# Two row tiles at a time through the low-rank path: column halves for the first factor, row halves for the second

## The diff under test

Row tiles are handled in pairs (a, b). `z2` of a pair is one run of 32 matmuls: tile a goes to output partitions 0 to 63, tile b to 64 to 127, each accumulated over all 16 blocks. `z3` takes the 64 partitions of one tile only, against the matching half of `wcm16`, and alternates between the tiles; it runs in two stages, output columns 0 to 1023 of both tiles and later 1024 to 2047 of both, with each tile's half in its own half of `zps`. The count of matmuls stays. `xT` has four buffers where it had three, the moments and row maximum of tile 2 and the rounding of tile 1 move into the prologue, the multiplication by `D_vec` becomes a step of its own (`dterm`), and the order on every engine is set by pair. In the diff, `zcount(c, h)` is the count of `p_z3` and `a_zs` at which half h of tile c is done.

```diff
 M32 = float(1.5 * 2.0 ** 23)
 M16 = 1536.0
 NU = 6
-NX = 3
+NX = 4
 SR = 8
 NS = 4
...
         st = lambda c, k, n=1: stats[:, c % SR, k:k + n]
+        zcount = lambda c, h: 4 * (c // 2) + 2 * h + c % 2 + 1
         @block.sync
         def _(sync):
             def uload(c):
...
             transpose(1)
             uload(2)
             uload(3)
-            for c in range(C):
-                if c + 4 < C:
-                    if c == 0:
-                        sync.wait_ge(p_wt, NT)
-                    if c == 1:
-                        sync.wait_ge(a_wq, NT)
-                    uload(c + 4)
-                if c + 2 < C:
-                    transpose(c + 2)
+            sync.wait_ge(p_wt, NT)
+            sync.wait_ge(a_wq, NT)
+            for a in range(0, C - 2, 2):
+                if a + 4 < C:
+                    uload(a + 4)
+                transpose(a + 2)
+                transpose(a + 3)
+                if a + 5 < C:
+                    uload(a + 5)
             for i in range(NU):
                 sync.wait_ge(o_st[(C - NU + i) % NU], ring(C - NU + i, NU))
...
                 scalar.activation(out=xn[:, c % 2, :], in_=v16[:, c % 2, :], func=ACT.Identity,
                                   scale=st(c, XS)).then_inc(a_xn, 1)
-            def z2evict(c):
-                scalar.wait_ge(p_z2, 2 * c + 2)
-                if c >= 2:
-                    scalar.wait_ge(p_z3, 2 * (c - 2) + 2)
-                scalar.activation(out=z2sb[:, c % 2, :], in_=zps[:, 0:128] if c else ffnps[:, 1024:1152],
+            def z2evict(p):
+                scalar.wait_ge(p_z2, 2 * p + 2)
+                if p >= 2:
+                    scalar.wait_ge(p_z3, 4 * (p - 2) + 4)
+                scalar.activation(out=z2sb[:, p % 2, :], in_=zps[:, 0:128] if p else ffnps[:, 1024:1152],
                                   func=ACT.Identity).then_inc(a_z2, 1)
-            def zevict(c):
+            def zevict(c, h):
                 if c >= 2:
                     scalar.wait_ge(d_out, c - 1)
-                for h in range(2):
-                    scalar.wait_ge(p_z3, 2 * c + h + 1)
-                    scalar.activation(out=zs[:, c % 2, h * 1024:(h + 1) * 1024],
-                                      in_=zps[:, h * 1024:(h + 1) * 1024], func=ACT.Identity,
-                                      scale=st(c, XS)).then_inc(a_zs, 1)
+                scalar.wait_ge(p_z3, zcount(c, h))
+                scalar.activation(out=zs[:, c % 2, h * 1024:(h + 1) * 1024],
+                                  in_=zps[:, (c % 2) * 1024:(c % 2 + 1) * 1024], func=ACT.Identity,
+                                  scale=st(c, XS)).then_inc(a_zs, 1)
             def silu(c):
                 scalar.wait_ge(d_y, 2 * c + 2)
...
                     moments(0)
                 if oc == 5:
                     moments(1)
+                if oc == 12:
+                    moments(2)
                 quant(oc)
                 if oc >= 1:
                     wevict(oc - 1)
...
                     z2evict(0)
             wevict(NT - 1)
             xnorm(0)
-            for c in range(C):
-                zevict(c)
-                if c >= 1:
-                    silu(c - 1)
-                if c + 2 < C:
-                    moments(c + 2)
-                if c + 1 < C:
-                    xnorm(c + 1)
-                    z2evict(c + 1)
+            xnorm(1)
+            for a in range(0, C, 2):
+                zevict(a, 0)
+                if a >= 1:
+                    silu(a - 1)
+                if a + 3 < C:
+                    moments(a + 3)
+                zevict(a + 1, 0)
+                if a + 4 < C:
+                    moments(a + 4)
+                zevict(a, 1)
+                silu(a)
+                zevict(a + 1, 1)
+                if a + 2 < C:
+                    xnorm(a + 2)
+                    z2evict(a // 2 + 1)
+                    xnorm(a + 3)
             silu(C - 1)
         @block.vector
...
                                      op1=ALU.mult).then_inc(d_v, 1)
             def rnd(c):
-                vector.wait_ge(p_z2, 2 * c + 2)
+                vector.wait_ge(p_z2, 2 * (c // 2) + 2)
                 sl = xT[:, c % NX, :, :].rearrange("p a b -> p (a b)")
                 vector.tensor_scalar(out=sl, in0=sl, scalar1=M32, scalar2=M32, op0=ALU.add,
                                      op1=ALU.subtract).then_inc(d_rnd, 1)
...
                                             in1=brep[:, h * 1024:(h + 1) * 1024],
                                             op0=ALU.mult, op1=ALU.add).then_inc(d_y, 1)
-            def ssum(c):
+            def dterm(c):
                 vector.wait_ge(a_xn, c + 1)
                 vector.tensor_mul(out=xn[:, c % 2, :], in0=xn[:, c % 2, :],
                                   in1=drep[:]).then_inc(d_t, 1)
+            def ssum(c):
                 vector.wait_ge(d_t, c + 1)
-                vector.wait_ge(a_zs, 2 * c + 2)
+                vector.wait_ge(a_zs, zcount(c, 1))
                 vector.tensor_add(out=zs[:, c % 2, :], in0=zs[:, c % 2, :],
                                   in1=xn[:, c % 2, :]).then_inc(d_s, 1)
...
                     scaled(1)
                 if oc == 9:
                     rnd(0)
+                    rnd(1)
+                if oc == 13:
+                    rowmax(2)
             wback(NT - 1)
             wevict(NT - 2)
             wevict(NT - 1)
-            for c in range(C):
-                if c >= 1:
-                    yhalf(c - 1, 1)
-                ssum(c)
-                if c >= 1:
-                    gate(c - 1)
-                yhalf(c, 0)
-                if c + 2 < C:
-                    rowmax(c + 2)
-                if c + 1 < C:
-                    rnd(c + 1)
-                if c + 2 < C:
-                    scaled(c + 2)
+            for a in range(0, C, 2):
+                b = a + 1
+                if a >= 1:
+                    yhalf(a - 1, 1)
+                if a + 2 < C:
+                    scaled(a + 2)
+                if a >= 1:
+                    gate(a - 1)
+                yhalf(a, 0)
+                if b + 2 < C:
+                    rowmax(b + 2)
+                dterm(a)
+                if b + 2 < C:
+                    scaled(b + 2)
+                yhalf(a, 1)
+                ssum(a)
+                dterm(b)
+                gate(a)
+                yhalf(b, 0)
+                if a + 2 < C:
+                    rnd(a + 2)
+                    rnd(b + 2)
+                ssum(b)
+                if a + 4 < C:
+                    rowmax(a + 4)
             yhalf(C - 1, 1)
             gate(C - 1)
...
                     if t == NT - 1:
                         mm.then_inc(p_wt, 1)
-            def z2(c):
-                tensor.wait_ge(x_tr[c % NX], ring(c, NX))
-                if c >= 1:
-                    tensor.wait_ge(a_zs, 2 * (c - 1) + 2)
+            def z2(p):
+                for c in (2 * p, 2 * p + 1):
+                    tensor.wait_ge(x_tr[c % NX], ring(c, NX))
+                if p >= 1:
+                    tensor.wait_ge(a_zs, 4 * (p - 1) + 4)
                 for t in range(NT):
-                    h = 64 * (t % 2)
-                    mm = tensor.matmul(zps[h:h + 64, 0:128] if c else ffnps[h:h + 64, 1024:1152],
-                                       wbr2[:, t, :], xT[:, c % NX, t, :],
-                                       start=(t < 2), stop=(t >= NT - 2))
-                    if t >= NT - 2:
-                        mm.then_inc(p_z2, 1)
-            def z3(c):
-                tensor.wait_ge(a_z2, c + 1)
-                if c >= 1:
-                    tensor.wait_ge(a_zs, 2 * (c - 1) + 2)
-                for og in range(4):
-                    mm = tensor.matmul(zps[:, og * 512:(og + 1) * 512], z2sb[:, c % 2, :],
-                                       wcm16[:, og * 512:(og + 1) * 512], start=True, stop=True)
-                    if og % 2 == 1:
-                        mm.then_inc(p_z3, 1)
+                    for k in range(2):
+                        h = 64 * k
+                        mm = tensor.matmul(zps[h:h + 64, 0:128] if p else ffnps[h:h + 64, 1024:1152],
+                                           wbr2[:, t, :], xT[:, (2 * p + k) % NX, t, :],
+                                           start=(t == 0), stop=(t == NT - 1))
+                        if t == NT - 1:
+                            mm.then_inc(p_z2, 1)
+            def z3(p, h):
+                if h == 0:
+                    tensor.wait_ge(a_z2, p + 1)
+                    if p >= 1:
+                        tensor.wait_ge(a_zs, 4 * (p - 1) + 4)
+                else:
+                    tensor.wait_ge(a_zs, 4 * p + 2)
+                for j in range(2):
+                    og = 2 * h + j
+                    for k in range(2):
+                        r = 64 * k
+                        mm = tensor.matmul(zps[:, (2 * k + j) * 512:(2 * k + j + 1) * 512],
```

(39 more changed lines are left out.)

## What the kernel has to compute

```python
# u: (8, 4096, 2048); rank 64, state 256
xn = layernorm(u)                                   # over the last axis
st = butterfly(xn @ W_b_rank @ W_b_state, A)        # 8 levels of 2x2 factors
s  = st @ W_c_rank @ W_c_model + D_vec * xn
w_q, w_scale = round(weight / w_scale), max|weight| per row / 127     # int8
x_q, x_scale = round(xn / x_scale),     max|xn|     per row / 127     # int8
g  = silu((x_q @ w_q.T) * x_scale * w_scale + bias)
out = u + s * g
```

## The kernel as it stood

| | |
|---|---|
| time, median of 3 (lowest to highest) | 623.61 us (623.17 to 624.56) |
| profiled execution: time, span of its slowest core | 623.77 us, 622.2 us |
| busy: TensorE, VectorE, ScalarE, GpSimd | 539.9, 489.3, 376.7, 63.1 us |
| chain that ended last, by engine | PE 83%, DVE 8%, DMA 3%, issue 3%, ACT 2% |
| of it `ffn` L506, `z3` L495, `z2` L484 | 72%, 4%, 3% |
| moments on ScalarE, two passes (L210, L213) | 1909 and 2005 ns |

### Its profile

One profiled execution on the slowest core, in us unless ns is written; L12 is line 12 of the kernel. 1 busy time (PEld: TensorE's weight loads), 2 busy tenths in 40 slices (PEclk: granted clock), 3 DMA queues, 4 the chain that ended last, 5 costly groups with the idle time before them and its releaser, 6 DMA issues.

```text
span 622.2 us, 8623 instructions; the slowest of 8 cores (619.2 to 622.2 us)
## 1 busy us (share of the span) xinstructions
PE 539.9 (87%) x3008; PEld 263.6 (42%) x3008; DVE 489.3 (79%) x534; ACT 376.7 (61%) x334; POOL 63.1 (10%) x89
## 2 busy tenths in 40 slices
PE   0327384599999999999999999999999999999990
PEld 0126353444444444444444444444444444444440
DVE  0677887678888888888888888888888888888653
ACT  0277667766666666666666666666666666666321
POOL 3011110001111111111111111111111111101000
PEclk9985567699999999999999999999999999999996
DMA  8838596146556565556556565555555555533411
GB/s 233 249 135 166 190 282 241 68 89 172 174 173 172 170 170 170 169 170 170 170 169 171 170 183 173 175 176 173 177 174 173 177 172 176 170 101 103 102 67 69
DMA packets 80764, 102.41 MB, mean 165 GB/s; under 512 B 70290, under 2 KB 70354, under 8 KB 70482
## 3 DMA queue, kind: packets, MB, share of 16 engines
q1 hardware_dynamic: 71168, 50.34, 32.7%
q0 software_dynamic: 7136, 50.87, 22.6%
q10 hardware_dynamic: 2418, 0.66, 0.5%
HBM read 52.05 MB, written 33.55 MB: 138 GB/s over the span
## 4 chain that ended last, share of the span: by engine, by line
PE 83%; DVE 8%; DMA 3%; issue 3%; ACT 2%; DVEq 0%; ACTq 0%; POOLq 0%
PE ffnps L506 72%; PE zps L495 4%; DVE wstat L318 4%; PE zps L484 3%; DMA wcrS<-Wcr 3%; PE tps L472 2%; DVE stats L340 1%; DVE wq L329 1%; DVE wT L335 1%; PE ffnps L527 1%; DVE ub L397 0%; ACT zs L235 0%; ACT wq L195 0%; ACT wT L200 0%; DVE wbsB L309 0%
## 5 line engine op out<-in xcount | busy, mean ns | idle before, releaser
L506 PE MATMUL ffnps<-wT,xT 128*128 128x512 f16 x2048 | 456.4, 381 | 0.0
L506 PEld LDWEIGHTS ffnps<-wT,xT 128*128 128x128 f16 x2048 | 199.1, 98 | 239.6 <-issue 5.1
L235 ACT ACTIVATE zs<-zps,stats 128x1024 f16<-128x1024 f32 x64 | 67.8, 1111 | 165.8 <-PE zps L495 165.8
L376 DVE SCALAR_TENSOR_TENSOR y<-ffnps,stats,brep 128x1024 f16<-128x1024 f32 x64 | 82.0, 1281 | 21.3 <-PE ffnps L506 21.2
L340 DVE TENSOR_REDUCE stats<-q 128x1 f32<-128x2048 f32 x32 | 72.9, 2277 | 8.9 <-ACT q L213 8.9
L397 DVE TENSOR_TENSOR ub<-zs,ub 128x2048 f32<-128x2048 f16 x32 | 73.4, 2293 | 3.7 <-DVE zs L394 0.5
L241 ACT ACTIVATE y<-y 128x2048 f16<-128x2048 f16 x32 | 61.1, 1908 | 11.7 <-DVE y L376 11.7
L213 ACT ACTIVATE q<-ub,stats 128x2048 f32<-128x2048 f32 x32 | 64.2, 2005 | 3.0
L220 ACT ACTIVATE xn<-v,stats 128x2048 f16<-128x2048 f16 x32 | 63.6, 1987 | 0.0
L210 ACT ACTIVATE q<-ub 128x2048 f32<-128x2048 f32 x32 | 61.1, 1909 | 0.1
L472 PE MATMUL tps<-ident,wq 128*128 128x128 f16 x256 | 28.1, 298 | 36.9 <-DVE wq L329 36.7
(11 more groups left out here) (64 smaller groups left out, 204.2 us busy)
## 6 DMA issues: line engine op xcount, KB each, us to landing
ub<-u SPq DMA_DIRECT2D x32, 1024.0 KB, 7.1
out<-ub POOLq DMA_DIRECT2D x32, 1024.0 KB, 4.2
stg<-Wff POOLq DMA_DIRECT2D x16, 1024.0 KB, 10.5
wbrS<-Wbr ACTq DMA_DIRECT2D x1, 512.0 KB, 26.8
wcm<-Wcm POOLq DMA_DIRECT2D x2, 256.0 KB, 17.9
xT<-v SPq DMA_TRANSPOSE x32, 4.5
wbsA<-Wbs ACTq DMA_DIRECT2D x1, 64.0 KB, 11.8
wcrS<-Wcr ACTq DMA_DIRECT2D x1, 64.0 KB, 18.1
```

The costliest lines, as they stand in the source:

```text
L235: scalar.activation(out=zs[:, c % 2, h * 1024:(h + 1) * 1024], in_=zps[:, h * 1024:(h + 1) * 1024], func=ACT.Identity, scale=st(c, XS)).th ...
L376: vector.scalar_tensor_tensor(out=y16[:, c % 2, h * 1024:(h + 1) * 1024], in0=ffnps[:, h * 1024:(h + 1) * 1024], scalar=st(c, XS), in1=bre ...
L506: mm = tensor.matmul(ffnps[:, og * 512:(og + 1) * 512], xT[:, c % NX, t, :], wT[:, t, og * 512:(og + 1) * 512], start=(t == 0), stop=(t == ...
```

## Forecast, written ahead of the run

The prediction took TensorE to bound the kernel from about 130 us on. From 623.6 us it took off 13 for the second factor and added 2 for the start: about 612 us, range 607 to 620.

## Timing with the edit

The edit hardly moved the run time (-0.43%).

The kernel after took 622.11 us in the median of eight runs beside 623.80 us before. In some executions several cores show a lower granted TensorE clock and the time is longer (here in three of the eight, of 644 to 719 us); the ratios and the ranges of times given from here on leave these out. The other five took 620.06 to 622.55 us; the ratio is 0.9957, with a 95% interval of 0.9943 to 0.9970, so the kernel after is faster by 0.4%. The profiled execution took 621.40 us, with a span of 619.8 us on its slowest core.

What follows compares the result with a forecast made beforehand.

Steps and rivals of the forecast that it cites:

- the 13 and 2 us of the sum: Whole kernel: 13 us gained by the second factor over 32 tiles, 2 us lost at the start, from 623.6 us.
- TensorE sets the time from about 130 us on: From about 130 us: TensorE, busy for all of 300 to 400 us, alone forms the chain, at 15.35 us a tile.
- The second factor on two row halves gains 9 to 14 us: Second factor in the loop: overlapping row halves cut 0.86 us a tile to 0.43 to 0.57, over 32 tiles.
- The factor of 1.5 that the prediction read for the column halves: First factor: 16 matmuls take 0.57 us instead of 0.86 in a row, so column halves already overlap by 1.5.
- The start costs 1 to 3 us: Prologue and first pair: tile 2's row maximum and moments, and evictions queued behind moments, cost 1 to 3 us.
- a late transpose in the steady state: Steady loop: tile b's transpose lands in 4.5 us, issued an estimated 8 us before `z2` needs it; no stall expected.
- The rival, that the row halves do not overlap and the start, with a late transpose or eviction per pair, costs some 3 us: Second factor and start: nothing gained, some 3 us lost, about 627 us; chance of slower 0.10.

## Afterwards

### Why the direction was right and the time too low

The prediction was 612 us, in a range of 607 to 620. The kernel after took 622.11 us; by the ratio it is 0.4% faster.

**The main cause.** The steady part gained about what was forecast, and the start took most of it back. On the slowest core, from the second factor of tile 2 to the end, the kernel took 463.71 us instead of 474.56, a gain of 10.85 us. It came to that point at 156.09 us instead of 147.64, a loss of 8.45 us: 4.83 from a later first factor in the prologue, 5.04 from longer weight blocks behind it, less 1.42 at the head of the loop. The difference of 2.4 us is what the span fell. Beside the 13 and 2 us of the sum, the gain was some 2 us short and the loss 6.5 us too large. With the statistics of tile 2 (its moments on ScalarE and its row maximum on VectorE) moved back from the prologue to the head of the loop, the time was 616.9 to 617.1 us; with, besides, the first pair's first factor split so that it does not wait for tile 1's transpose, it was 615.77 us.

**TensorE sets the time from about 130 us on: right only from 148 us.** From 157 to 600 us TensorE waits for no other engine and no transfer on any core; it is busy for all of 300 to 400 us, and VectorE's 85 us of work there hid behind it. From the third pair on no transpose or eviction held it up, as forecast. But on the slowest core the chain reaches the second pair's first factor, at 148.06 us, through tile 3's moments, row maximum and transpose, and on every core TensorE waited 1.4 to 2.3 us there for a transpose.

**The second factor on two row halves gains 9 to 14 us: the total was right, the way to it in part luck.** The sum took 13 us for this term; from the second factor of tile 2 to the end, 15 pairs, the gain was 10.6 us in the median of the cores. A pair of tiles fell from 30.70 to 30.03 us, which makes 10.0 of it. The prediction gave all of this to the second factor, at 0.29 to 0.43 us a tile, and left the first factor at its 0.57 us a tile. It did not count what the step from full-array to half-array matmuls and back costs. With the 0.10 us by which `ffn` takes longer ahead of matmuls on half the array (7.01 us for 32 of them and not 6.91), the second factor saved 0.44 us a pair, 0.22 a tile, less than the range; the first factor, one run of matmuls where there were two, saved 0.23 us a pair that the sum had at nothing. The halves themselves overlap fully: in the trace the second of two alternating matmuls starts under 0.01 us behind the first. So it is with the first factor's, of which two start every 0.056 us, where one alone, a quarter as long as an `ffn` matmul of 0.216 us, would take an estimated 0.054. The factor of 1.5 that the prediction read for the column halves was full overlap with the two steps on top.

That the gain needs the halves to work at once was shown by putting both tiles' matmuls on the same half, with order and waits unchanged: a stage (four matmuls of the second factor, two for each tile) took 0.97 us instead of 0.54, the steady part grew by 12.9 us, and the kernel took 632.83 us, longer than before the change. The Trainium skill (TensorEngine Tiling (Array Packing), Theoretical Speedup) gives up to twice the speed where the contraction needs no more than 64 rows; the trace agrees, with 0.97 / 0.54 = 1.8 between one half and two, and only 0.86 / 0.54 = 1.6 against the full array that it replaced.

**The start costs 1 to 3 us: wrong, and this is the step that failed.** It cost 8.45 us on the slowest core and 6.3 in the median of the eight. The prediction saw the row maximum of 2.3 us and the moments move into the prologue and the idle TensorE there, and treated that idle time as room. It was not room. The prologue quantizes and transposes the weight in 16 blocks, and in the late ones VectorE and ScalarE follow each other; TensorE's idle time there is its wait for them. The moments on ScalarE made VectorE wait 2.65 us, and the row maximum took 2.28 us of VectorE itself: two steps of 4.0 us became 6.9 and 6.4. Without the statistics there, the prologue behind the first factor went from 39.5 back to 34.3 us. With them moved to a block where ScalarE was idle, it was 37.2. Not all of that was loss: done at the head of the loop, the statistics lengthened the stretch up to tile 2 by 3.8 us, against 5.3 saved, since on ScalarE an eviction that TensorE needed stood behind them and TensorE waited 6.2 us for it. With the statistics moved and the wait for tile 1's transpose (below) removed, the start still lost 3.7 us in the median, above the 1 to 3 that the sum allowed.

**A wait that the sum did not have.** The pair's first factor needs the transposes of both tiles already in the prologue. Tile 1's landed 16.1 us after its issue on the slowest core, and TensorE waited 4.76 us for it, where it had waited 0.73 for something else before; that is 4.0 of the 4.83 us. On four of the eight cores it did not wait at all, but the slowest core sets the time. The prediction looked for a late transpose in the steady state, where 4.5 us was the median to land, and not in the prologue, where the weight is loading. It could be read from the trace before: there too tile 1's transpose took 15.9 us on the slowest core and landed at 87.6 us, 3.7 us behind the start of the first factor there. With the first factor split, its start on the latest core went from 88.8 to 84.4 us and the time to 618.71 us.

**The rival, that the row halves do not overlap and the start, with a late transpose or eviction per pair, costs some 3 us: wrong** in its first half, by the 0.54 us of a stage. Its second half fell short: the start alone cost 6.3 us in the median, and from the third pair on TensorE waited for neither.

**What stays open.** The kernel with both edits is still 3 to 4 us above 612. Its loop starts with a stretch of 32.2 us up to tile 2 where the kernel before needs 29.0. On its slowest core the chain goes through the moments of tiles 2 and 3 on ScalarE, tile 3's row maximum and its transpose, and TensorE waits 4.1 us for an eviction behind these moments. Whether another order of ScalarE would hide that was not tried, so this cause is read from the trace and not shown by a run.

### What to carry to other kernels

Idle time of the engine that sets the steady pace is no room for other engines' work in a stretch where that engine waits for them: before moving work into a prologue, look at what ends its waits there. A change that needs two tiles before a step starts needs them at the first step too, where transfers were slower here; look up how long the transfer takes in that stretch and not in the median. When matmuls move to half the array, count the steps into and out of each run of them, some 0.2 us together here, and merge such runs. Count a steady gain and a start's loss separately, from one marked instruction to the end, on every core.

### What the runs showed that I had not expected

Four matmuls over 64 rows, all on one row half, took 0.97 us, longer than the 0.86 us of four over the full 128 rows. The matmuls themselves are no slower: they start 0.216 us apart as the full ones do. The steps from `ffn` into the stage and out of it take 0.31 us each instead of 0.216, and the same steps stand around a stage with alternating halves, which pays for them by its overlap.

Tile 1's transpose in the prologue landed in 16.1 us on one core and in 7.5 us on another of the same execution, while the weight was loading; what parted them was not tried. Answers on the transfers of `xT` from 60 to 95 us show it, of the slowest core and of core 2, and, third, of the slowest core of the kernel before:

```profile
DMA to landing us min/median/max: 16.1/16.1/16.1
```

```profile
DMA to landing us min/median/max: 7.5/7.5/7.5
```

```profile
DMA to landing us min/median/max: 15.9/15.9/15.9
```

Over the eight cores of the kernel before it took 7.3 to 15.9 us, and no core's first factor waited for it.

The cores part: their spans run from 613.8 to 619.8 us in the profiled execution, where before they ran from 619.2 to 622.2. With the wait for the transpose removed alone they still ran from 610.8 to 617.2, so that wait alone does not explain the spread, and what does was not followed.
